# Moving both tiles' first mass to ScalarE and reordering the search in the second attention step of a graph-network kernel

**Profile.** How to read it: one execution, slowest core, us unless ns; L and a number is a source line. 1 busy time by engine, 2 the same in 40 slices (tenths; PEclk the granted TensorE clock), 3 DMA queues, 4 the chain that set the end, 5 groups by cost and what they waited for, 6 DMA issues and landing times. The chain is left out here.

```text
span 4130.5 us, 58888 instructions
## 1 busy us (share of the span) xinstructions
PE 3112.2 (75%) x17028; PEld 2197.8 (53%) x17028; DVE 2956.6 (72%) x7586; ACT 1847.0 (45%) x1771; POOL 299.1 (7%) x167
## 2 busy tenths in 40 slices
PE   0999862778778778757399948859999888691899
PEld 0888740556556556414255525535555555571678
DVE  3444536988988888278888888988888884157644
ACT  2344425778778777144244524425445542212100
POOL 0777300000000000000000000000000000002000
PEclk9999986889889889989799979979999999896999
DMA  4999550000000000134144524424444444331377
GB/s 132 373 385 388 199 172 1 5 4 4 4 6 4 4 6 6 47 99 143 51 149 149 149 78 132 139 81 150 147 145 147 135 142 123 116 97 56 137 280 274
DMA packets 357062, 501.72 MB, mean 121 GB/s; under 512 B 28848, under 2 KB 229872, under 8 KB 356848
## 3 DMA queue, kind: packets, MB, share of 16 engines
q1 hardware_dynamic: 347632, 487.06, 35.4%
q10 hardware_dynamic: 9216, 12.59, 0.8%
HBM read 390.48 MB, written 109.05 MB: 121 GB/s over the span
## 5 line engine op out<-in xcount | busy, mean ns | idle before, releaser
L55 PE MATMUL a_ps_o<-VF,a_WT 128*128 128x256 f32 x4096 | 926.8, 380 | 0.0
L55 PEld LDWEIGHTS a_ps_o<-VF,a_WT 128*128 128x128 f32 x4096 | 778.6, 191 | 121.1
L55 PE MATMUL a_ps_s<-a_ring 128*128 128x512 f16 x3072 | 734.8, 380 | 37.9 <-DMA a_ring<-fbs_d 30.7
L521 ACT ACTIVATE a_WT<-a_ps_t 128x512 f32<-128x512 f32 x512 | 294.8, 596 | 1015.0 <-PE a_ps_t L412 1013.1
L55 PE MATMUL a_ps_l<-KH,QS 128*128 128x512 f16 x512 | 242.7, 474 | 552.9 <-DVE a_E L576 541.4
L55 PEld LDWEIGHTS a_ps_s<-a_ring 128*128 128x128 f16 x3072 | 291.3, 98 | 362.0 <-DMA a_ring<-fbs_d 61.7
L634 DVE SCALAR_TENSOR_TENSOR a_work<-a_E,a_point 128x4096 f32<-128x4096 f32 x96 | 429.8, 4477 | 4.3
L55 PEld LDWEIGHTS a_ps_l<-KH,QS 128*128 (+1 forms) x512 | 57.3, 112 | 694.9 <-DVE a_E L576 616.9
L55 PE MATMUL sx_ps<-V,sx_hl 128*128 (+2 forms) x3072 | 346.5, 275 | 106.5 <-POOL sx_hl L1172 101.9
L412 PE MATMUL a_ps_t<-ident,a_factor 128*128 128x128 f32 x2048 | 321.1, 295 | 83.9 <-ACT a_WT L521 59.9
L55 PEld LDWEIGHTS sx_ps<-V,sx_hl 128*128 128x128 f16 x3072 | 299.4, 98 | 153.5 <-issue 103.2
(11 more groups left out here) (247 smaller groups left out, 3636.9 us busy)
## 6 DMA issues: line engine op xcount, KB each, us to landing
a_ring<-fbs_d SPq DMA_DIRECT2D x544, 256.0 KB, 3.1
sx_raw<-adj_t_in SPq DMA_DIRECT2D x128, 512.0 KB, 5.7
hl_d<-sx_hl SPq DMA_DIRECT2D x128, 512.0 KB, 5.0
a_ring<-hl_d SPq DMA_DIRECT2D x512, 128.0 KB, 2.7
sh_raw<-adj_t_in SPq DMA_DIRECT2D x128, 512.0 KB, 4.8
VF<-rows_d SPq DMA_DIRECT2D x16, 512.0 KB, 7.6
fb_d<-a_second ACTq DMA_DIRECT2D x32, 256.0 KB, 2.0
mfb_rows<-fb_d SPq DMA_DIRECT2D x32, 256.0 KB, 2.6
```

What stands on the lines that cost most here:

```text
L55: return nc.tensor.matmul(out, lhsT, rhs, start=start, stop=stop, skip_group_check=True)
L521: act.activation(WT[:, m % HC], ps_t[:, m % TS], ACT.Copy).then_inc(wT_copied, 1)
```

**Starting point.**

| what | value |
|---|---|
| median of 3 runs (lowest to highest) | 4129.51 us (4122.78 to 4131.86) |
| profiled execution: time, span | 4132.31 us, 4130.5 us |
| TensorE (PE) busy | 3112.2 us, 75% |
| VectorE (DVE) busy | 2956.6 us, 72% |
| ScalarE (ACT) busy | 1847.0 us, 45% |
| VectorE mass, L634 (both steps) | x96, 4477 ns each |
| matmuls of the second product (`a_ps_s`), first to last | 1810.9 to 3476.4 us |

**Task.**

```python
N, D_IN, D_ATTN, STEPS, P_NUC, TAU = (2048, 256, 64, 2, 0.9, 1.0)   # N is not used: the arrays have 4096 rows

def _adj_from_feats(Xa, W1, W2, W3):
    Q = Xa @ W1
    K = Xa @ W3
    logits = Q @ W2 @ K.T / TAU
    idx = jnp.argsort(-logits, axis=1)
    vals = jnp.take_along_axis(logits, idx, axis=1)
    csum = jnp.cumsum(jax.nn.softmax(vals, axis=1), axis=1)
    k_i = jnp.sum(csum < P_NUC, axis=1) + 1
    ...
    masked = jnp.where(keep, logits, -jnp.inf)
    return jax.nn.softmax(masked, axis=1)
...
for s in range(STEPS):
    A = _adj_from_feats(Xa, W1, W2, W3)
    Xf = Rf @ Xf
    Xb = Rb @ Xb
    Xa = A @ Xa
    Z = Z + (Xf @ U1[s] + Xb @ U2[s] + Xa @ U3[s])
```

**Change tried.** In the second step (`R` is 3) ScalarE makes the first mass of both tiles, one after the other, and signals once behind both; VectorE makes none. `dve_settle` moves behind the second round's mass of tile 0. `dve_begin` for the next pair moves between the two candidate searches. ScalarE takes the exponentials of both tiles ahead of the second half of the weights of tile 0. In both steps one small VectorE operation that joins the two sums becomes two.

```diff
+    MQ = 1 if R == 1 else G
...
-        npoint = sb("npoint", [P, 1])
-        excess = sb("excess", [P, 1])
-        balance = sb("balance", [P, 1])
+        npoint = sb("npoint", [P, MQ])
+        excess = sb("excess", [P, MQ])
+        balance = sb("balance", [P, MQ])
...
             act.wait_ge(point_ready, k + 1)
-            act.activation(npoint[:], point[0][:, 0, 0:1], ACT.Copy, scale=-1.0)
-            act.drain()
-            act.activation(junk[:], E[p][0][:], ACT.Relu, bias=npoint[:], accum_out=excess[:], saturate=False)
-            act.drain()
-            act.activation(junk[:], E[p][0][:], ACT.Sign, bias=npoint[:], accum_out=balance[:],
-                           saturate=False).then_inc(mass_ready, 1)
+            act.activation(npoint[:], point[0][:, 0, 0:MQ], ACT.Copy, scale=-1.0)
+            for q in range(MQ):
+                act.drain()
+                act.activation(junk[:], E[p][q][:], ACT.Relu, bias=npoint[:, q:q + 1], accum_out=excess[:, q:q + 1],
+                               saturate=False)
+                act.drain()
+                last = act.activation(junk[:], E[p][q][:], ACT.Sign, bias=npoint[:, q:q + 1],
+                                      accum_out=balance[:, q:q + 1], saturate=False)
+            last.then_inc(mass_ready, 1)
...
             if not last:
                 act_exp(act, k + 1, o, 0)
+            if not last:
+                act_exp(act, k + 1, o, 1)
             if not first and HALVES == 2:
                 act_weights(act, k - 1, 0, 1)
-            if not last:
-                act_exp(act, k + 1, o, 1)
...
             dve.wait_ge(mass_ready, k + 1)
-            dve.tensor_scalar(gap[:, 0:1], balance[:], 0.5, N / 2, ALU.mult, ALU.add)
-            dve.drain()
-            dve.scalar_tensor_tensor(at[:, 1, 0:1], at[:, 0, 0:1], gap[:, 0:1], excess[:], ALU.mult, ALU.add)
+            dve.tensor_scalar(gap[:, 0:MQ], balance[:], 0.5, N / 2, ALU.mult, ALU.add)
+            dve.drain()
+            dve.tensor_tensor(gap[:, 0:MQ], gap[:, 0:MQ], at[:, 0, 0:MQ], ALU.mult)
+            dve.drain()
+            dve.tensor_tensor(at[:, 1, 0:MQ], gap[:, 0:MQ], excess[:], ALU.add)
             dve.drain()
...
             for r in range(1, R + 1):
-                if r > 1:
+                if r == 1:
+                    for q in range(MQ, G):
+                        dve_mass(dve, p, q, r)
+                else:
                     dve_mass(dve, p, 0, r)
+                if r == min(R, 2) and not first:
+                    dve_settle(dve, k - 1, o)
+                if r == 1:
+                    dve_first_mass(dve, k)
+                else:
                     dve.drain()
-                dve_mass(dve, p, 1, r)
-                if r == 1:
-                    if not first:
-                        dve_settle(dve, k - 1, o)
-                    dve_first_mass(dve, k)
+                    dve_mass(dve, p, 1, r)
                 dve.drain()
                 dve_advance(dve, p, r)
                 if r == min(R, 2):
                     dve_exchange(dve, k, o, first, last)
-            for q in range(G):
-                dve_candidates(dve, p, q, main)
-            if not last:
+            dve_candidates(dve, p, 0, main)
+            if R > 1 and not last:
+                dve_begin(dve, k + 1, o)
+            dve_candidates(dve, p, 1, main)
+            if R == 1 and not last:
                 dve_begin(dve, k + 1, o)
```

**Forecast.** TensorE was taken to pace ordinary turns of the second step. Added losses of 24, 22, 3 and 4 us sum to 53 on 4129.5, near 4182 us; predicted 4180 us, between 4145 and 4205.

**Effect.** Slower: a run takes 1.3% more time than it did.

The changed kernel takes 4180.27 us (median of 4 runs, 4176.39 to 4185.65) against 4129.98 us before (4122.78 to 4131.86): a ratio of 1.0126, 95% interval 1.0113 to 1.0139. It is 50 us slower, a change of 1.3% and clear of the noise. The profiled execution took 4178.62 us, with a span of 4176.7.

The account below looks back on a forecast made before the run.

Parts of the forecast that it names:

- Who sets the pace: Ordinary turns, second step: TensorE sets the pace; VectorE waits 5.77 us for ScalarE's factor, so 4.48 us less work has slack.
- An earlier guess does not start the mass earlier: ScalarE, second step: its mass starts behind weight copies paced by TensorE, so an earlier guess does not start it earlier.
- Ordinary turns: Second step: mass 7.6 us later, VectorE some 2 us late at the weights; twelve turns at 2 us give 24 us.
- Turns that repeat the search: Three turns of the second step: VectorE has no slack, so the whole 7.4 us shows, 22 us together.
- The exponentials of both tiles together bring nothing: ScalarE's exponentials in the changed order: they fit an idle stretch similar to the mass's and bring nothing.
- the split operation: VectorE's added operation in the first step: 16 x 0.24, about 4 us more.
- The small terms: First turn, about 3 us more, and VectorE's added operation in the first step, about 4 us more.
- the first turn: First turn of the second step: adds about 3 us.
- the terms for the second mass: ScalarE's later second mass, second step: 24 us in ordinary turns, 22 in three repeating turns, about 3 in the first.

**Why the prediction was right.**

The main cause: in the second attention step ScalarE makes a second first mass of 7.7 us per turn right behind the other (the first mass of a tile is the sum above its first guess). VectorE waits for both, so it reaches the weights late, copies TensorE's logits late, and TensorE stands longer: over 14 turns its wait for these copies grew from 274.7 to 309.1 us. With the second mass put back on VectorE, and all else as changed, the kernel took 4139.2 us instead of 4180.3. With all passes left on ScalarE, but tile 0's moved ahead into a stretch where ScalarE stood idle, it took 4140.5. So it is not the amount of work on ScalarE, it is when its last pass ends. In the three turns that repeat the search, which make half of the loss, it takes one thing more: the repeat was moved behind the wait for the first mass.

- *Who sets the pace.* The prediction said that TensorE's order paces an ordinary turn and that VectorE had about 5.8 us of slack before the weights. This held. VectorE's work fell by 4.48 us per turn and gained nothing. Over six ordinary turns VectorE was busy 490.06 of 572.17 us before and 464.74 of 585.24 us after: less busy, and the turns longer. Nor did it gain with tile 0's mass moved ahead, when VectorE was early at the weights again: 464.89 of 575.57 us. The Trainium skill, "Perfetto Trace Analysis", section "Identifying the Most-Contended Engine", takes the occupancy of VectorE and ScalarE, and for TensorE its share of peak throughput (MFU) and the busy share of the weight loads (321.27 of the 572.17 us, 56%), to find the engine to optimize first. By occupancy VectorE, at 86%, would be one to relieve; the measured turns do not bear that out here, and the wait at the weights decided.
- *An earlier guess does not start the mass earlier.* It held: the guess was there at 2900.27 us and ScalarE used it at 2920.63, behind the weight copies that stand ahead of it in program order. With tile 0's mass moved up in that order, its pass waited 1.93 us for the guess and then ran at once. The Trainium skill, "TensorE: Matmul & The Clock Gate", section "Architectural detail: the array is 16× 32×32, not 1× 128×128", says of ScalarE and VectorE that they "are strict FIFO"; the trace agrees, with the 20 us between guess and pass.
- *Ordinary turns.* Some 2 us were forecast for each: 7.6 us later mass less the slack. In one turn VectorE was 2.0 us late at the weights and TensorE's idle 7.21 us instead of 5.24; the mean turn grew by 2.1. But only 1.5 of the 2.1 us left when the late mass was taken out, by putting it back on VectorE or by moving tile 0's ahead (96.1 us per turn in both, against 97.6). The other 0.6 us stayed while VectorE again waited about 6 us at the weights, so the mechanism does not explain them. The count was off by one: there were 11 such turns, 23.6 us. The twelfth is the last, where VectorE has 37 us of slack, and it became 2.4 us shorter.
- *Turns that repeat the search.* The prediction gave 7.4 us each, as VectorE has no slack there; 7.8 us each were measured, 23.4 us in three. The missing slack is not the whole reason. With the repeat put ahead of the wait, so that ScalarE's passes run beside it, these turns fell from 159.9 to 148.9 us, 3 below the kernel before, and the kernel to 4153.0 us. So the loss needs both the second mass and the repeat moved behind the wait, which the prediction did not say.
- *The exponentials of both tiles together bring nothing.* It held: the moves alone, without the second mass and the split operation, measured 1.0000 (0.9991 to 1.0009) of the kernel before.
- *The small terms.* For the first turn 3 us were forecast and the stage grew by 0.4. VectorE did wait 15.75 us for the two masses and used them 7.9 us later in the stage than before. But by the next turn's weights this was made up: VectorE had one mass less, 4.5 us, and an idle of 3.19 us that the kernel before has in that turn is not there. For the split operation 4 us were forecast, in the first step alone; that step took 3.0 us more. By the times of two kernels that differ in that operation alone (1.0023 and 1.0000 of the kernel before, with intervals of about 0.1% to each side) it is 7 to 10 us. So this term was probably sized too small; where the rest lies is open.

The sum was 53 us and the measured loss 50.3. That they lie so close is in part luck: the terms for the second mass add up to 49 us, and about 40 went with it; the rest was put at 4 us, and about 10 stayed.

**What to carry to other kernels.**

Work that is moved off an engine with slack gains nothing, and it costs as soon as the engine that takes it over delivers later than that slack. So before moving a step, put the wait of the giving engine (here 5.8 us) beside the delay of the result (here 7.6 us). An engine that runs in program order needs the place as well as the time: with the passes behind the weight copies the kernel lost 50 us, with tile 0's in an idle stretch ahead of them about 11, no more than stays without the second mass. Turns that take an unusual path (here three of fourteen) must be costed apart: here they made half of the loss. And moves must be costed together: the later repeat cost nothing alone, and about 27 us beside the second mass.

**What the runs showed of the hardware.**

Around the check that skips the code of the repeated search, VectorE can stand idle while it waits for nothing that the profile shows. The second turn of the second step has it. With the check right ahead of the use of a mass that was ready, VectorE stood 4.02 us there. The kernel before has a mass of 4.47 us in front of the check; there VectorE stood 0.15 us behind the check, and 3.19 us two operations later:

```profile
1866.54 0.15 DVE L626 TENSOR_SCALAR a_gap<-a_balance 128x1 f32<-128x1 f32 x1 [0.15 <-issue]
...
1870.18 0.16 DVE L693 TENSOR_TENSOR a_side_of<-a_point,a_T 128x2 f32<-128x2 f32 x1 [3.19 <-issue]
```

In its later turns no such idle above 1 us stands at these places, so this is no fixed price of the skip; the cause is not shown. In the turns that repeat the search VectorE stands idle ahead of the first operation behind the skipped inner levels, three times and 10.6 us in all, in both kernels.
